# A Mamba stack's SiLU by one ScalarE function, with its feeds in another order, on eight cores of Trainium2

**Trace summary.** The page is one execution under the profiler, slowest core; times in us unless marked ns, Lnnn a source line. Parts: engine busy times, 40 slices in busy tenths (PEclk is TensorE's granted clock), DMA queues, the critical chain, the costliest instruction groups (busy, mean ns, idle before and its releaser), DMA issues. The chain is left out here.

```text
span 697.2 us, 8796 instructions; the slowest of 8 cores (690.7 to 697.2 us)
## 1 busy us (share of the span) xinstructions
PE 543.8 (78%) x2695; PEld 375.9 (54%) x2695; DVE 515.3 (74%) x827; ACT 385.0 (55%) x986; POOL 367.4 (53%) x226
## 2 busy tenths in 40 slices
PE   6009107899886689994999999899996898989896
PEld 4009004557563257772776676677765435754474
DVE  4899876467467957546999999999999175537553
ACT  4550002567428424345878878779775167346833
POOL 0558000146212812313989989889899286207620
PEclk9559557999998899996999999999999999989999
DMA  2888100000003300006254264362460000000000
GB/s 64 269 293 269 46 0 1 1 1 2 1 16 86 127 0 1 0 3 184 65 206 139 92 227 102 130 227 64 165 224 4 1 1 1 1 0 1 2 1 15
DMA packets 24683, 52.88 MB, mean 76 GB/s; under 512 B 8863, under 2 KB 11964, under 8 KB 24124
## 3 DMA queue, kind: packets, MB, share of 16 engines
q1 hardware_dynamic: 23628, 52.16, 23.6%
q10 hardware_dynamic: 1008, 0.17, 0.1%
HBM read 51.69 MB, written 0.56 MB: 75 GB/s over the span
## 5 line engine op out<-in xcount | busy, mean ns | idle before, releaser
L1243 POOL TENSOR_TENSOR m_hs<-m_hs,m_c_ring 128x1024 f32<-128x1024 f32 x64 | 149.8, 2363 | 14.4 <-DVE m_hs L1129 14.4
L1129 DVE TENSOR_TENSOR_SCAN m_hs<-m_bank,m_inp 128x1024 f32<-128x1024 f32 x64 | 144.4, 2278 | 2.3 <-ACT m_bank L1066 1.7
L948 PE MATMUL m_bank<-m_hs,w_c_ident 128*128 128x256 f32 x512 | 123.8, 391 | 1.9 <-POOL m_hs L1243 1.9
L948 PEld LDWEIGHTS m_bank<-m_hs,w_c_ident 128*128 128x128 f32 x512 | 96.7, 194 | 24.5 <-POOL m_hs L1243 7.7
L1235 POOL TENSOR_TENSOR m_inp<-m_b_ring,m_du 128x1024 f32<-128x1024 f32 x24 | 56.7, 2361 | 23.2 <-DMA m_b_ring<-m_rows 23.2
L1066 ACT ACTIVATE m_bank<-w_c_pos,m_decay 128x255 f32<-128x255 f32 x128 | 53.1, 462 | 13.1 <-DVE m_hs L1129 12.9
L1066 ACT ACTIVATE m_bank<-m_delta,m_decay 128x255 f32<-128x255 f32 x128 | 53.1, 463 | 12.8 <-DVE m_hs L1129 12.6
L2666 PE MATMUL p_gbank<-p_prod,w_c_ident 128*128 128x128 f32 x112 | 14.6, 293 | 38.9 <-POOL p_prod L2635 38.9
L1145 DVE TENSOR_TENSOR m_inp<-m_b_ring,m_bank 128x1024 f32<-128x1024 f32 x32 | 38.6, 1205 | 4.2 <-DMA m_b_ring<-m_rows 4.2
L2878 ACT ACTIVATE p_ht<-p_tps 32x512 f32<-32x512 f32 x1 | 1.1, 1072 | 66.2 <-PE p_tps L2886 66.2
L2007 POOL TENSOR_TENSOR a_prob<-a_prob,a_rden 128x512 f32<-128x512 f32 (+1 forms) x16 | 23.5, 1468 | 25.3 <-DVE a_rden L2300 25.3
(11 more groups left out here) (506 smaller groups left out, 1379.2 us busy)
## 6 DMA issues: line engine op xcount, KB each, us to landing
m_c_ring<-m_rows SPq DMA_DIRECT2D x36, 512.0 KB, 9.7
m_b_ring<-m_rows SPq DMA_DIRECT2D x27, 512.0 KB, 9.4
w_m_tap_rows<-in_m_tap_rows SPq DMA_DIRECT2D x4, 512.0 KB
m_b_ring<-m_rows SPq DMA_DIRECT2D x8, 256.0 KB, 5.9
w_m_in_w<-in_m_in_w SPq DMA_DIRECT2D x5, 256.0 KB
w_c_pos<-in_c_pos SPq DMA_DIRECT2D x1, 1024.0 KB, 8.1
w_moe_gate<-in_moe_gate SPq DMA_DIRECT2D x1, 1024.0 KB
w_moe_up<-in_moe_up SPq DMA_DIRECT2D x1, 1024.0 KB
```

The costliest lines, as they stand in the source:

```text
L948: ins = mm(y_ps[u % 2][:, h], C.ident[:], hs[:, q % 2, h, s, :], start=False, stop=j == STEPS[-1] and s == 3)
L1129: v.tensor_tensor_scan(flat(hs[:, q % 2, h]), flat(dA[h]), flat(inp[:, q % 2, h]), 0.0, ALU.mult, ALU.add)\
L1243: nc.gpsimd.tensor_tensor(hs[:, q % 2, h], hs[:, q % 2, h], c_ring[:, q], ALU.mult)\
```

**Timings so far.**

| what | value |
|---|---|
| median of 3 executions | 715.13 us (701.91 to 723.77) |
| the profiled execution | 699.07 us |
| its span, slowest core | 697.2 us (all: 690.7 to 697.2) |
| busy: TensorE, VectorE, ScalarE, GpSimd | 78%, 74%, 55%, 53% |
| 408 to 436 us, inside the stack: TensorE busy | 25.98 of 28.00 us |
| the same: VectorE | 27.62 us |
| the same: ScalarE | 22.47 us |
| the same: GpSimd | 26.17 us |
| the same: granted clock of TensorE | 1.00 |
| 546 to 697 us, the last layer: VectorE, ScalarE, GpSimd | 80.06, 81.51, 62.55 of 151.00 us |

**Computes.**

```python
def _mamba(x, in_w, cw, cb, xpw, dtw, dtb, A_log, Dp, ow):
    B, L, _ = x.shape
    xz = x @ in_w
    u, z = jnp.split(xz, 2, axis=-1)
    up = jnp.pad(u, ((0, 0), (D_CONV - 1, 0), (0, 0)))
    uc = cb + sum((up[:, k:k + L, :] * cw[:, k] for k in range(D_CONV)))
    u = jax.nn.silu(uc)
    proj = u @ xpw
    ...
    delta = jax.nn.softplus(dt @ dtw + dtb)
    ...
        dA = jnp.exp(d_t[..., None] * A)
        h = dA * h + (d_t * u_t)[..., None] * b_t[:, None, :]
        y = jnp.einsum('bdn,bn->bd', h, c_t)
    ...
    y = y * jax.nn.silu(z)
    return y @ ow
for i in range(in_proj_w.shape[0]):
    y = _mamba(x, ...)
    x = _layer_norm(y + x, ln_w[i], ln_b[i])
```

**Change tried.** ScalarE makes u and silu(z) by its function Silu, in one block `gates` between the decays of steps 4 and 5, with a table loaded ahead of it and the former one loaded after it. VectorE's `make_u` and `make_sz` go, and with them a tensor with the negated bias. VectorE's own feeds stand at other places in its list. TensorE's `project_x` stands ahead of the third sum, `add_out` ahead of `begin_y`, the last but one sum of a turn after the next turn has begun, and `spread_b` after the sixth sum. Three unused products are added between the norm and the first products of both rotary feed-forwards, one more at the end of the permutation scan.

```diff
@@ norm_ffn, TensorE, after the variances
             if busy:
                 keep_busy(nc, C, up_ps[:, BANKS - 1, :], 2)
+            elif shifted:
+                keep_busy(nc, C, up_ps[:, BANKS - 1, :G], 3)
@@ mamba_stack, TensorE
             for u in TURNS:
                 more = u + 1 in TURNS
+                if u:
+                    add_up(u - 1, 6)
                 center(u + 1)
                 if u:
                     add_up(u - 1, 7)
+                    add_out(u + 1)
                 begin_y(u)
-                if u:
-                    add_out(u + 1)
                 variance(u + 1)
...
                 add_up(u, 1)
+                if more:
+                    project_x(u + 1)
                 add_up(u, 2)
                 if more:
-                    project_x(u + 1)
                     project_dt(u + 1)
-                add_up(u, 3)
-                add_up(u, 4)
+                for j in (3, 4, 5):
+                    add_up(u, j)
                 if more:
                     spread_b(u + 1)
-                add_up(u, 5)
-                add_up(u, 6)
+            add_up(TURNS[-1], 6)
@@ mamba_stack, ScalarE
-            def sigmoid_u(u):
...
-            def exp_z(u):
+            def gates(u):
+                act.preload_act_table_set("silu_and_others")
+                act.wait_ge(convolved.sem, convolved.at(u))
+                for h in range(H):
+                    ins = activation(u_t[u % 2][:, h, :], head[:, h], ACT.Silu, bias=col[u // 2][:, 0, h:h + 1])
+                ins.then_inc(u_made.sem, u_made.step(u))
                 act.wait_ge(z_made.sem, z_made.at(u))
-                activation(sig_z[:], y_ps[u % 2], ACT.Exp, scale=-1.0).then_inc(z_exped.sem, z_exped.step(u))
...
+                if u >= 2:
+                    act.wait_ge(gated.sem, gated.at(u - 2))
+                activation(sz[u % 2][:], y_ps[u % 2], ACT.Silu).then_inc(sz_made.sem, sz_made.step(u))
+                act.preload_act_table_set("natural_log_exp_and_others")
...
                 decays(u, 3)
                 decays(u, 4)
                 if more:
-                    sigmoid_u(u + 1)
+                    gates(u + 1)
...
                 decays(u, 5)
                 if more:
-                    exp_z(u + 1)
+                    copy_low(u + 1)
                 decays(u, 6)
                 if more:
-                    copy_low(u + 1)
-                    log_z(u + 1)
                     softplus(u + 1)
                 decays(u, 7)
                 if more:
                     copy_delta(u + 1)
                     copy_du(u + 1)
                     decays(u + 1, 0)
-                    sigmoid_z(u + 1)
                     skips(u + 1)
@@ mamba_stack, VectorE
-            def make_u(u):
...
-            def make_sz(u):
...
                 scan(u, 0)
                 if u:
                     close(u - 1)
+                scan(u, 1)
                 feed(u, 1, 0)
-                scan(u, 1)
                 scale(u + 1)
                 scan(u, 2)
+                scan(u, 3)
                 feed(u, 2, 0)
-                scan(u, 3)
+                feed(u, 3, 0)
                 scan(u, 4)
-                if more:
-                    make_u(u + 1)
-                else:
+                if not more:
                     scale(LAST[0])
-                feed(u, 3, 0)
                 scan(u, 5)
                 scan(u, 6)
                 if more:
                     make_du(u + 1)
                 scan(u, 7)
                 if more:
                     feed(u + 1, 0, 0)
-                    make_sz(u + 1)
                     feed(u + 1, 0, 1)
@@ moe, GpSimd
-                nc.gpsimd.tensor_scalar(minus_bias[:, l], C.w[f"m3{l}_col"][:, 0, :], -1.0, None, ALU.mult)
@@ permutation_scan, TensorE, while ScalarE copies the turned states
-                keep_busy(nc, C, idle_ps[:, :G], 1)
+                keep_busy(nc, C, idle_ps[:, :G], 2)
```

More of the change, by code:

```diff
@@ L777, in mamba_stack @@
     in_w, col, xp_w, dt_w, a_log, out_c = (name_w(k) for k in ("in_w", "col", "xp_w", "dt_w", "a_log", "out_w"))
-    x_low, bias, tap_w = C.stack["x_low"], C.stack["bias"], [w[:].rearrange("p k (h c) -> p k h c", h=H) for w in name_w("tap_rows")]
+    x_low, tap_w = C.stack["x_low"], [w[:].rearrange("p k (h c) -> p k h c", h=H) for w in name_w("tap_rows")]
     with ExitStack() as ctx:
@@ L787, in mamba_stack @@
         sq, rstd = (sb(f"m3_{k}", [P, 2, S]) for k in ("sq", "rstd"))
-        sig, sig_z, mag, skip = (sb(f"m3_{k}", [P, H, S]) for k in ("sig", "sig_z", "mag", "skip"))
+        mag, skip = (sb(f"m3_{k}", [P, H, S]) for k in ("mag", "skip"))
         banks = ps("m3_bank", [P, 8, 512])
@@ L810, in mamba_stack @@
         squared, var_logged, rooted = (marks(k, NORMS) for k in ("squared", "var_logged", "rooted"))
-        u_exped, u_logged, u_sig, z_exped, z_logged, z_sig, low_copied = (
-            marks(k, REST) for k in ("u_exped", "u_logged", "u_sig", "z_exped", "z_logged", "z_sig", "low_copied"))
+        low_copied = marks("low_copied", REST)
         magged, mag_exped, mag_logged, delta_copied = (marks(k, REST) for k in ("magged", "mag_exped", "mag_logged", "delta_copied"))
@@ L1007, in shift @@
                     .then_inc(shifted.sem, shifted.step(n))
-            def sigmoid_u(u):
+            def gates(u):
+                act.preload_act_table_set("silu_and_others")
                 act.wait_ge(convolved.sem, convolved.at(u))
                 for h in range(H):
[L1012 to L1017, removed]
-            def exp_z(u):
-                act.wait_ge(z_made.sem, z_made.at(u))
-                activation(sig_z[:], y_ps[u % 2], ACT.Exp, scale=-1.0).then_inc(z_exped.sem, z_exped.step(u))
[L1023 to L1029, removed]
+                    ins = activation(u_t[u % 2][:, h, :], head[:, h], ACT.Silu, bias=col[u // 2][:, 0, h:h + 1])
+                ins.then_inc(u_made.sem, u_made.step(u))
+                act.wait_ge(z_made.sem, z_made.at(u))
+                if u >= 2:
+                    act.wait_ge(gated.sem, gated.at(u - 2))
+                activation(sz[u % 2][:], y_ps[u % 2], ACT.Silu).then_inc(sz_made.sem, sz_made.step(u))
+                act.preload_act_table_set("natural_log_exp_and_others")
             def copy_low(u):
@@ L1167, in scale @@
                         .then_inc(normed.sem, normed.step(n))
-            def make_u(u):
[L1170 to L1173, removed]
-            def make_sz(u):
-                dve.wait_ge(z_sig.sem, z_sig.at(u))
-                v.tensor_tensor(sz[u % 2][:], y_ps[u % 2], sig_z[:], ALU.mult).then_inc(sz_made.sem, sz_made.step(u))
             def make_du(u):
@@ L1184, in make_du @@
                     dve.wait_ge(fed.sem, fed.at((u - 1, 3, 0)))
+                dve.wait_ge(u_made.sem, u_made.at(u))
                 v.tensor_tensor(du_ps, head, u_t[u % 2][:], ALU.mult).then_inc(du_made.sem, du_made.step(u))
@@ L1501, in moe @@
         next_mag, mean_w = sb("moe_next_mag", [P, 2, G]), sb("moe_mean_w", [P, 4, 2])
-        u_t, sz, x_low, delta, du, minus_bias = (C.stack[k] for k in ("u0", "sz0", "x_low", "delta0", "du0", "bias"))
+        u_t, sz, x_low, delta, du = (C.stack[k] for k in ("u0", "sz0", "x_low", "delta0", "du0"))
         dt_w, out_w = C.w["m30_dt_w"], [C.w[f"m3{l}_out_w"] for l in range(4)]
@@ L3046, in __init__ @@
         self.stored = ctx.enter_context(semaphore(nc, "stored"))
-        kept = [ctx.enter_context(nc.sbuf_tensor(f"m3_{n}", [P, *shape], F32)) for n, shape in (("du0", [2, SEQ]), ("bias", [4, 2]))]
+        kept = ctx.enter_context(nc.sbuf_tensor("m3_du0", [P, 2, SEQ], F32))
         self.mask = ctx.enter_context(nc.sbuf_tensor("mask16", list(w["c_mask"].shape), BF16))
@@ L3062, in __init__ @@
         self.stack = {"u0": lent[:, 0:2, :], "sz0": lent[:, 2:4, :], "x_low": lent[0:64, 4:6, :], "delta0": lent[:, 6:8, :],
-                      "du0": kept[0], "bias": kept[1]}
+                      "du0": kept}
         self.eps, self.one, self.undo, self.eps_squared = (self.w["c_scalars"][:, n:n + 1] for n in range(4))
```

**Effect.** New time over old: 0.9927, so faster.

Measured side by side in eight executions each, the kernel after takes 696.23 us in the median and the kernel before 701.70 us. The ratio is 0.9927, with a 95% interval of 0.9898 to 0.9955; executions in which one die was disturbed are left out of it. That is 5.1 us of 701.7, within 2%. The profiled execution after took 693.64 us, against 699.07 us of before, and its cores' spans are 689.4 to 691.8 us, against 690.7 to 697.2.

What follows compares the result with a forecast made beforehand. VectorE and GpSimd were taken as full in a stack turn; 27.42 - 26.85 = 0.57 us, times seven turns, made 4 us, and the added products were given nothing. It predicted 710 us, range 696 to 719.

Steps and rivals of the forecast that it cites:

- VectorE and GpSimd are full in a turn: In a middle stack turn of 27.42 us: GpSimd needs 26.0 us, VectorE is busy 27.62 of 28.00 us.
- The 1.4 us taken off VectorE: In each of seven stack turns VectorE loses its work for u and gated z and could turn in 26.0 us.
- A turn of 26.85 us: Stack turn after the change, by a chain with GpSimd's sixth product, the sixth sum and 1.13 us of spreading; 27.42 before.
- The forecast of 4 us for seven turns: Stack: 0.57 us gained a turn, times seven turns, with an upper bound of 10 us.
- An estimated wait of 0.9 us: Stack turn: the scan of step 5 waits for decays behind ScalarE's block of table loads, u and z.
- The strongest case for slower: Stack: ScalarE's block holds up the decays over 2 us a turn; about 722 us; slower by over 2% given 0.03.
- seven equal gains: Stack: each of seven turns gains 27.42 - 26.85 = 0.57 us.
- the added products stand where TensorE waits: Permutation scan's end and both rotary feed-forwards: the added products fall in TensorE's waits and are given nothing.
- the level of 710 us: Whole kernel: predicted time 710 us, range 696 to 719, with chance 0.93 for within 2%.

**Why the prediction was right or wrong.**

**The main cause.** The change made the kernel faster by 5.1 us (0.9927, 0.9898 to 0.9955) because the stack's turns and its end are shorter: with the stack's part of the change alone, and none of the idle products, the kernel took 0.9926 of the time of before (0.9905 to 0.9946). In the traces six turns went from 27.43 to 27.06 us each (2.22 us together), and from the last turn's first scan to the next layer it takes 37.78 instead of 38.92 us (1.14 us). What both hang on is the order of VectorE's list: its second scan now stands ahead of a feed, so GpSimd gets that scan's states earlier and waits 0.42 us for them in a turn, where it had waited 1.57. With that one feed put back ahead of the scan, and the SiLUs left on ScalarE, a turn took 28.18 us, longer than before the change, and the end 38.90 us, as before. Whether the work taken off VectorE (27.02 us busy in a turn before, 25.82 after) was needed too was not run. Its 27.02 us would just fit into a turn of 27.05 us, so the new order without the SiLUs on ScalarE stands as an untested rival. Nor was it run what the SiLUs on ScalarE give with every list in its old order.

**VectorE and GpSimd are full in a turn: right for VectorE, wrong for GpSimd.** Before, VectorE was busy 27.02 of 27.41 us. GpSimd was busy 25.58 us and waited for scans in the rest, 14.4 us in the whole stack, which stood in the rows that the forecast was made from. After, no engine is the limit. The turn is a loop over VectorE, GpSimd and TensorE that runs over the second scan, GpSimd's sixth product, the sixth sum and the spreading of B's first rows.

**The 1.4 us taken off VectorE shorten the turn: not enough by itself in the kernel after.** The forecast named this work and never the order of feed and second scan. With the work off VectorE, TensorE's new order in place and only the feed back where it had been, a turn took 0.76 us more than before the change. So the shorter turn that was forecast came with a step that the forecast didn't contain, which is luck.

**A turn of 26.85 us, by the sixth product, the sixth sum and the spreading: the second half of the loop, and 0.2 us short.** It is 27.05, so a turn gave 0.36 us and not 0.57. The forecast gave no sum for the 26.85. The run with the feed put back lengthened the turn by just the 1.12 us of that feed. The forecast of 4 us for seven turns is 2.2 us in the six that can be compared.

**An estimated wait of 0.9 us of the scan of step 5 (VectorE's sixth in a turn) for decays behind the table loads: 0.62 us, and it costs nothing.** With Identity in place of Silu and no table load the turn stayed at 27.06 us, and VectorE waited 0.87 instead of 0.21 us for the spreading. The strongest case for slower, over 2 us of stall from that block, was thereby far off. A load is 1.28 us in the rows, and the next instruction starts 1.30 us after it. The Trainium skill (ScalarE: Activation LUTs, What ACT_TABLE_LOAD costs) has the same 1283 ns, and adds a drain of about 1380 ns for every switch; the rows here, with the decays at 419.49 us behind a load at 418.19, show no such time, and the measurement decides.

**Missed: the end of the stack.** The forecast had seven equal gains and nothing behind the last scan. GpSimd is the last there, with four products in a row, and it starts them earlier by what its second product no longer waits (0.43 us instead of 1.58): 1.15 us, where 1.14 are measured. With the feed put back the stretch was 38.90 us again.

**Wrong: the added products stand where TensorE waits, so they were given nothing.** That they fit the gap is true of their own time and says nothing of the clock. The one at the permutation scan's end alone, in the kernel before, gave 0.9977 (0.9964 to 0.9990), 1.6 us. Without it, 3 of 8 cores had just got the full clock back there and fell to half of it again, for 3.4 or 6.8 us, which cost each of them 1.5 or 2.8 us; with it none of 8 fell. The time is that of the slowest core: over the executions the mean core gained 0.7 us and the slowest 1.7. For those in the feed-forwards nothing is right as far as can be measured: the changed kernel without them had 0.9940 (0.9913 to 0.9967), with them 0.9927 (0.9898 to 0.9955), so a difference of less than some 3 us would not show.

**Wrong: the level of 710 us.** It was set from the median of three executions, 715.13 us; the same kernel has a median of 701.70 us in eight. Against 701.70 us, 710 us is a slowdown of 8 us, where the kernel became 5.1 us faster. That the step of 5.1 us from 715.13 to 710 is as large as the measured one is chance: the sum behind it was 4 us, so 1.1 us of it had no term, and in the sum the turns were too large (4 us for seven, 2.2 us measured in six of them) and two were missing (1.14 us at the stack's end, 1.6 us by the clock behind the permutation scan). A level should have come from the profiled execution, 699.07 us, and the shortest of the three, 701.91 us.

**Open.** What the idle product at the permutation scan's end gave alone isn't seen on top of the stack: 0.9926 x 0.9977 is 0.990. The whole change has 0.9927, whose interval just reaches 0.990, but without the feed-forwards' products it has 0.9940 (0.9913 to 0.9967), which doesn't. Whether later falls of the clock (three cores near 619 us) take it back wasn't settled. Of the mean span's 3.7 us the stack has 3.5. Over the executions behind the ratio the stack's change alone shortened the mean core by 4.4 us (694.6 to 690.2) and the slowest by 5.3 us (698.4 to 693.0), so the one profiled execution doesn't hold the whole gain. Why the slowest core gained that much is only partly told, by the core-to-core falls of the clock, and by the stretch ahead of the stack's first scan, where cores differ by 3 us in either kernel.

**What to carry to other kernels.**

Taking work off a full engine gives time only until the next loop of waits closes: follow one such loop over all engines, from a point of one turn to the same point of the next, and check the order of the list as well as its length, since here a feed of 1.12 us on the wrong side of a scan outweighed all the rest of the change: 28.18 us a turn with it there, 27.42 before, 27.05 with it behind the scan. An idle product that fits a gap may still matter by the clock behind it; look at the granted clock of every core there, not only at the slowest core's or at a mean: here 3 of 8 cores had a fall, and one product of 256 columns took it away. And a level isn't read from a median of three executions that lie 22 us apart.

**What was not expected of the hardware.**

- With the spreading (1.13 us) moved ahead of a sum, TensorE stood idle for 1.54 us in one piece in each turn, and the granted clock fell to half for 3.4 us in 12 of the 48 turns compared (six of each core). In every other profile these turns ran at full clock. A turn with such a fall took 29.44 instead of 27.75 us.
- Two table loads a turn on ScalarE, which is busy 22.4 of 27.05 us, cost nothing: 27.06 us without them.
- The falls of the clock differ between cores that run the same program: behind the permutation scan 7 of 16 cores fell, for 3.4 or 6.8 us, and the others didn't, though all have the same lists. All six cores whose clock had risen 0.28 to 0.65 us ahead of the last transposes fell, and one of the other ten. With one product of 256 columns more, nine cores rose in that range and none fell there. One of all 48 cores with the product fell at 133.3 us.
